# Triangular score masks written by ScalarE into PSUM instead of added by a TensorE product

## The diff under test

In a diagonal unit (i = j) the mask product goes. ScalarE instead copies the triangle, four times side by side, into the PSUM bank as soon as its own exponential of two units earlier has emptied it (`seed`), and the score product accumulates onto that (`start=False`) after waiting for the new semaphore `seeded`. The very first unit keeps the product. The product and the copy of the next batch's values move from the third head to the second, with the waits that follow them.

```diff
+            def seed(h, v):
+                following = h.g * UNITS2 + v + 2
+                g, w = following // UNITS2, following % UNITS2
+                j, i = unit_pass2(w)
+                if i == j and g < B * NH:
+                    act.wait_ge(S["p2_exp"], following - 1)
+                    nc.scalar.activation(b_p2[:, w % 2].rearrange("p (e q) -> p e q", e=NE), bcast(k["causalT"][:], 1, NE),
+                                         ACT.Copy).then_inc(S["seeded"], 1)
 ...
                             nc.scalar.activation(prob(h, v).rearrange("p e q -> p (e q)"), b_p2[:, v % 2], ACT.Exp,
                                                  scale=SCALE).then_inc(S["p2_exp"], 1)
+                            seed(h, v)
                         between(bt, n, u)
 ...
-                wait(pe, S["p2_exp"], h.g * UNITS2 + v - 1)
+                seeded = i == j and h.g * UNITS2 + v > 0
+                if seeded:
+                    pe.wait_ge(S["seeded"], h.g * T + j)
+                else:
+                    wait(pe, S["p2_exp"], h.g * UNITS2 + v - 1)
 ...
                 ins = nc.tensor.matmul(bank, KS[...], QS[...],
-                                       start=True, stop=(i > j), skip_group_check=True)
-                if i == j:
+                                       start=not seeded, stop=(seeded or i > j), skip_group_check=True)
+                if i == j and not seeded:
                     ins = nc.tensor.matmul(bank, k["ident_bf"][:], bcast(k["causalT"][:], 1, NE),
                                            start=False, stop=True, skip_group_check=True)
 ...
-                if n == 2 and u == 8 and nx.real():      # ScalarE: copy of the next batch's values
+                if n == 1 and u == 8 and nx.real():
 ...
-                    if n == 3 and nx.real():             # TensorE, u == 1; the wait at u == 3 likewise
+                    if n == 2 and nx.real():
                         pe.wait_ge(S["V"], nx.num + 1)
 ...
-                if n == 2 and nx.real():                 # TensorE: product of the next batch's values
+                if n == 1 and nx.real():
                     if u == 8:
```

More of the change, by code:

```diff
@@ L786, in phase_ffn @@
     S = {n: sem("f_" + n) for n in (
-        "p1", "p1_reduced", "p2", "p2_exp", "values", "added", "sums", "OT", "mT", "mrow", "minus_max",
+        "p1", "p1_reduced", "p2", "p2_exp", "seeded", "values", "added", "sums", "OT", "mT", "mrow", "minus_max",
         "live01",
@@ L1298, in between @@
                         pe.wait_ge(S["mrow"], begun.g + 1)
-                    elif n == 3:
+                    elif n == 2:
                         pe.wait_ge(S["V"], nx.num + 1)
```

## The program it belongs to

```python
x = x + gnn(layernorm(x), adj, W, a)
# second layer, on layernorm(x):
sx = einsum('bsh,ndh->bnsd', x, hl_w) + hl_b
q = einsum('bnsd,neod->bneso', sx, wq)
k = einsum('bnsd,nod->bnso', sx, wk)
v = einsum('bnsd,nod->bnso', sx, wv)
causal = where(tril(ones((s, s))), 0.0, -inf)
scores = einsum('bnesd,bntd->bnest', q, k) * d ** 0.5 + causal
att = softmax(scores, axis=-1)
qkv = einsum('bnest,bntd->bnesd', att, v)
...   # expert gate, mix, layer norms, two small products, head gate
```

## The kernel as it stood

| | before |
|---|---|
| time, median of 3 | 1259.56 us |
| profiled execution: time, span | 1259.14 us, 1257.4 us |
| TensorE (PE) busy | 1107.9 us, 88% |
| VectorE (DVE) busy | 974.0 us, 77% |
| GpSimd (POOL) busy | 691.9 us, 55% |
| ScalarE (ACT) busy | 643.3 us, 51% |
| mean granted TensorE clock | 0.954 of full speed |

### Profiler output for the unedited kernel

One profiled execution on the slowest core, in us unless ns is written; L12 is line 12 of the kernel. 1 busy time (PEld: TensorE's weight loads), 2 busy tenths in 40 slices (PEclk: granted clock), 3 DMA queues, 4 the chain that ended last, 5 costly groups with the idle time before them and its releaser, 6 DMA issues.

```text
span 1257.4 us, 22193 instructions
## 1 busy us (share of the span) xinstructions
PE 1107.9 (88%) x7590; PEld 607.5 (48%) x7590; DVE 974.0 (77%) x2573; ACT 643.3 (51%) x1249; POOL 691.9 (55%) x615
## 2 busy tenths in 40 slices
PE   5787886789999999999999999999999999999842
PEld 3554554344555545454555454545455545555421
DVE  5997995556878787878787878888888878787542
ACT  4777885245455554545544545454545454545410
POOL 4676775023555565656555564656565655555653
PEclk8998998689999999999999999999999999999965
DMA  6323341657373746364646565655546374643000
GB/s 192 126 85 116 95 109 21 97 78 103 55 105 61 97 61 94 61 94 60 95 72 89 75 91 76 94 73 82 84 72 94 61 108 62 95 65 48 11 9 8
DMA packets 74528, 99.74 MB, mean 79 GB/s; under 512 B 8240, under 2 KB 35280, under 8 KB 74416
## 3 DMA queue, kind: packets, MB, share of 16 engines
q1 hardware_dynamic: 74416, 98.32, 47.8%
HBM read 21.36 MB, written 4.19 MB: 20 GB/s over the span
## 4 chain that ended last, share of the span: by engine, by line
PE 53%; DVE 23%; DMA 10%; POOL 5%; issue 5%; ACT 2%; SPq 1%; POOLq 0%; DVEq 0%; ACTq 0%
PE b_p L1226 10%; PE b_out L1263 9%; PE b_p L1243 7%; PE b_sum L1276 6%; DVE b_p L945 6%; DMA QS_low<-mrow 5%; DMA QS_high<-q 4%; PE b_tail L1364 3%; PE b_p L1246 3%; PE b_hp L613 2%; PE b_tail L1214 2%; PE b_p L1231 2%; DVE e L368 2%; DVE fx L1027 2%; DVE s_row_max L950 2%
## 5 line engine op out<-in xcount | busy, mean ns | idle before, releaser
L945 DVE CUSTOM_DVE_ANT_0 b_p<-b_p,causal 128x512 f32<-128x512 f32 (+1 forms) x512 | 316.7, 634 | 122.1 <-PE b_p L1226 121.9
L899 POOL TENSOR_TENSOR s_prob<-s_prob,s_prob_j 128x512 f32<-128x512 f32 x192 | 254.5, 1348 | 211.1 <-PE b_out L1263 205.9
L1204 ACT ACTIVATE s_prob_j<-b_p 128x512 f32<-128x512 f32 x384 | 219.8, 595 | 164.7 <-PE b_p L1243 110.5
L1204 ACT ACTIVATE s_prob<-b_p 128x512 f32<-128x512 f32 x256 | 152.5, 597 | 242.7 <-PE b_p L1243 144.2
L1226 PE MATMUL b_p<-KS,QS_low 96*128 96x256 f32 (+3 forms) x512 | 175.7, 401 | 21.8 <-DVE s_row_max L945 17.6
L1226 PE MATMUL b_p<-KS,QS_high 96*128 96x256 f32 (+3 forms) x512 | 157.4, 364 | 0.8
L950 DVE TENSOR_REDUCE s_row_max<-b_p 128x2 f32<-128x512 f32 (+1 forms) x192 | 132.0, 687 | 33.6 <-PE b_p L1231 32.7
L1226 PEld LDWEIGHTS b_p<-KS,QS_low 96*128 96x128 f32 x512 | 89.9, 196 | 134.3 <-DVE s_row_max L945 52.2
L1243 PE MATMUL b_p<-QS_low,KS 98*128 98x512 f32 x320 | 141.0, 441 | 10.5 <-DMA QS_low<-mrow 10.5
L1243 PE MATMUL b_p<-QS_high,KS 98*128 98x512 f32 x320 | 142.2, 446 | 1.9 <-ACT s_prob_j L1204 1.4
L1226 PEld LDWEIGHTS b_p<-KS,QS_high 96*128 96x128 f32 x512 | 88.3, 190 | 81.1 <-DVE s_row_max L950 26.8
(11 more groups left out here) (170 smaller groups left out, 2082.9 us busy)
## 6 DMA issues: line engine op xcount, KB each, us to landing
QS_low<-q SPq DMA_DIRECT2D x96, 256.0 KB, 5.6
QS_high<-q SPq DMA_DIRECT2D x96, 256.0 KB, 6.7
adj<-in_adj SPq DMA_DIRECT2D x16, 1024.0 KB, 5.4
KS<-s SPq DMA_DIRECT2D x48, 256.0 KB, 5.6
live<-live SPq DMA_DIRECT2D x64, 128.0 KB, 8.6
x_all<-in_x SPq DMA_DIRECT2D x16, 256.0 KB, 5.7
out<-fo SPq DMA_DIRECT2D x16, 256.0 KB, 5.2
QS_low<-mrow SPq DMA_DIRECT2D x32, 16.0 KB
```

Source lines behind the costliest of these rows:

```text
L899: nc.gpsimd.tensor_tensor(to, to, prob_j[:, v - T], ALU.add).then_inc(S["added"], 1)
L945: nc.vector.tensor_tensor_reduce(out=src, in0=src, in1=k["causal"][:, N - width:N], scale=1.0, scalar=-3e38, op0=ALU.add, op1=ALU.max, acc ...
L1204: nc.scalar.activation(prob(h, v).rearrange("p e q -> p (e q)"), b_p2[:, v % 2], ACT.Exp, scale=SCALE).then_inc(S["p2_exp"], 1)
```

## Forecast, written ahead of the run

The prediction took TensorE as nearly always busy, with VectorE next in a chain of waits between score products and row maxima. It summed 1259.6 - 43 (mask products) + 13 (copies) + zero (earlier value product) = 1230 us, range 1198 to 1262 us.

## Timing with the edit

Slower: a run takes 4.8% more time than it did.

The changed kernel takes 1319.32 us (1317.53 to 1320.83, four runs) against 1259.17 us before, a ratio of 1.0475 with a 95% interval of 1.0442 to 1.0507: slower by 60 us, where 1230 us was predicted. The profiled execution took 1320.83 us.

The account below looks back on a forecast made before the run.

Parts of the forecast that it names:

- 43 us of that come back: TensorE without 255 of 256 mask products: 38 us of the chain plus some 5 us of issue gaps, 43 us less.
- 5 us of issue gaps: Issue gaps in front of the mask products on TensorE, some 5 us counted as saved beside the chain's 38 us.
- 13 us for the copies: ScalarE's copies delay the next exponential and diagonal product: a fifth of them at a quarter of a microsecond, 13 us more.
- The estimate of 0.60 us a copy: Each of ScalarE's 255 copies of 128x512 takes 0.60 us, from exponentials of the same shape: 153 us, mostly in idle time.
- the earlier value product of the next batch: The value product moved one head sooner does the same work in free places: zero.
- strongest way to slower: Half of 255 copies keep TensorE's diagonal products waiting 0.60 us: +77 against -43, about 1294 us; slower overall had chance 0.12.

## Afterwards

### Why the prediction was wrong

The main cause of the 60 us is the order in which GpSimd and VectorE meet. With the mask products gone, TensorE makes the value product 0.24 us sooner for each product that counts; that releases GpSimd's 1.28 us additions 0.04 to 0.14 us ahead of VectorE's two negations of the row maxima, in the last and the first head of a batch, instead of 0.43 and 0.11 us behind the start of the first. Each negation instruction that comes second lasts about 1.2 us instead of 0.17; TensorE, which waits for the negated maxima, runs dry, and its granted clock falls behind the gap. Told to let the negation go first, with the copies in place and the mask products still gone, the changed kernel took 1244.27 us instead of 1319.32; the two negation instructions fell from 79.1 to 21.2 us in all, and TensorE's idle time right behind them from 45.9 us to none. In those two profiles TensorE's whole idle time fell by 37.5 us, and its busy time for the same instructions by 39.1 us as the mean clock rose from 0.904 to 0.944: about half of what was lost is waiting, and half is products at the lower clock.

The Trainium skill (SBUF — State Buffer, "Who interferes with whom") says that a VectorE instruction with two SBUF inputs contends with a GpSimd instruction that reads SBUF, as does one in a mode that uses both of VectorE's port pairs, that whichever issues first gets the shared pair for its whole instruction, and that the order of issue decides who waits. The trace agrees: the first half of a negation, which started 0.04 us behind an addition, took 1.27 us, and the second half, with two SBUF inputs, took 1.19 us behind the next addition. In which mode the first half ran, with its one input, no run shows. VectorE's mask-and-maximum, which takes its scores from PSUM, was not held up: in the changed kernel its 134 instructions of 128x512 that lay beside an addition took 694 ns in the median, the 76 that lay clear of all additions 693 ns.

- The prediction let TensorE bound the stretch: each mask product holds it for 0.24 to 0.32 us, and 43 us of that come back. The rows were read rightly as to the hold, and the value product did move up by 0.24 us. The step that failed was to treat that time as saved, without asking whom it releases earlier: GpSimd was not in the sum at all. (The 43 us also counted 5 us of issue gaps in front of the mask products; the row of the mask products shows 0.0 us of idle time there.)
- It gave back 13 us for the copies, a fifth of them at a quarter of a microsecond each. That was about right: TensorE's products waited 16.1 us, at 46 of 255 copies, in the changed kernel, and 22.5 us, at 56, in the one whose GpSimd waits for the negation. The estimate of 0.60 us a copy was right too (0.602).
- It put the earlier value product of the next batch at zero. Mis-sized: with GpSimd made to wait for the negation, putting that product back into the third head cost 21.7 us (1265.93 against 1244.27 us). The kernel before with the same wait of GpSimd took 1269.89 us; so with the product late, copies instead of mask products are worth 4 us, which is not clear of the noise, and together with the move 25.6 us. Most of what was expected of the copies comes only with the move.
- Its strongest way to slower had half of the copies keep TensorE waiting their full 0.60 us, 1294 us. The direction was the measured one, the mechanism was not. With the waits for the copies in place and the negations short, the kernel takes 0.9852 of the time before.
- The range of 1198 to 1262 us would have held the kernel whose order is kept (1244.27 us), not the one that was built, and even there partly by luck, since the move had been counted as nothing.

Three things stay open: why the clock is lower in two kernels without a long negation (the kernel before with the same wait, 8 us slower, and the ordered kernel with the product in the third head); what the move is worth without the copies; and whether the lost order alone would slow the kernel before. The run meant to show the last, with the value product ahead of a head's last score and mask products, took 1329.01 us but made GpSimd later, and no negation in it was long.

### What to carry to other kernels

When a change makes a busy engine earlier, look for the engines that it releases and for what they then meet: compare the start times of the neighbours in the trace, and treat a lead of a few tenths of a microsecond as a race that any edit can turn. A tiny instruction that takes as long as another engine's large one beside it is waiting, though the profile counts it as busy: compare its minimum and maximum, not its mean. A wait that fixes the order costs a semaphore and can be the difference between 1319 and 1244 us, but it is tried with the change, since the same wait cost the kernel before 8 us.

### What the hardware showed

- An instruction of 128x16 on VectorE went from 0.17 to 1.27 us when a 128x512 addition on GpSimd had started 0.04 us ahead of it; its partner with two SBUF inputs was caught in the same way at a lag of 0.1 us (1.23 us before the change).
- TensorE's granted clock did not go by the number of its products: it was 0.904 with 255 products fewer and the gaps behind the negations, 0.944 with the same products fewer and the negations short, and 0.916 with all products in place and a wait of 2.07 us for VectorE in 14 of 16 batches. In the changed kernel, 2 us with TensorE busy for 0.51 us were followed by about 7 us at the lower level. In the kernel before, the clock stayed at the upper level through 2 us with TensorE busy for 0.96 us (columns as in the other tables of 2 us: PE first, the clock third from the end):

```profile
700.00:702.00 2.00, 0.96 (x4) 0.27 (x2) 1.97 (x4) 1.15 (x3) 1.94 (x2) 1.00 0.03 8
```
